# Five engines, one loop: the first chunk of the next body's turn, copy and dense mask moved to the end of the body before it

## The chip, the cores and the metric

The kernel runs on one core of a Trainium2 chip. Five engines work side by side, each with its own stream of instructions: TensorE (PE, with its weight loads as PEld), VectorE (DVE), ScalarE (ACT), GpSimd (POOL) and SyncE (SP, which here only issues DMAs). They meet through semaphores alone. The metric is the device time of one execution in microseconds, the median of several runs; less is better.

## The reference

Four graph stages run one after the other on 100000 nodes with 64 features and 25000 edges sorted by destination. Each adds its result to x and normalizes. The change touches the first stage alone, a graph U-net of six blocks with two message-passing layers each:

```python
def mp_block(bi, x, src, dst, ew, emask, n_nodes):
    for l in range(N_MP):                       # 2 layers, 6 blocks: 12 layers
        msg = jnp.where(emask[:, None], ew[:, None] * x[src], 0.0)
        agg = jax.ops.segment_sum(msg, dst, num_segments=n_nodes)
        h = jnp.concatenate([x, agg], axis=-1)
        h = jax.nn.relu(h @ W1[bi, l] + b1[bi, l])
        h = h @ W2[bi, l] + b2[bi, l]
        x = x + h
    return (x, ew)
```

Between the blocks the top half of the nodes by score is kept (twice) and later put back (twice); the kernel does this with masks and factors and doesn't move nodes.

## The kernel before

**Edge chunks.** The 25000 edges are padded to 49 chunks of 512 (ECH). The tile X holds, for each edge column, the features of its source node on partitions 0 to 63 and of its destination node on 64 to 127. A layer on one chunk is: gather the sums of the source (POOL, four indirect DMAs) and load those of the destination (SP) into the ring GA; *turn* them with four transposes into the PSUM bank pGA (PE, `turn`, L392 to L401); *copy* pGA to sGA (ACT, `layer_act_0`, L429 to L433); two products into pH, of X (L418) and of sGA (L419); relu into sH (ACT, L439); a product into pY (L427); the residual into X (DVE, L444). Where the next layer's sums can be made at once ("fused"), a running segment sum along the edges follows (DVE scan, L328), is transposed (PE, L348), copied (ACT, L359 or L362) and stored to a table in HBM (ACT issues the DMA, L366). The next layer's gathers read that table, so they wait until all its stores have landed.

**Bodies and runs.** A layer is a hardware loop (`Fori`, L766) over 7 bodies (BODIES) of 7 chunks (UN) that are written out, with an eighth step for what lags a chunk behind. Every engine has its own `body` (SP L930, POOL L1072, ACT L1141, PE L1314, DVE L1592), and `unet` (L757) builds the same order of layers for each: blocks 0 and 1 each with barriers and a top-k behind them, then blocks 2 to 4 in a hardware loop over the blocks (L777), and block 5 written out behind it. So there are 12 runs of 7 bodies. Ahead of each run stands `layer_start`, a wait for the layer's weights.

**Dense chunks.** Nodes that no edge touches need the two products and the residual only. In block 1 (layers 2 and 3) each chunk of a body takes two halves of a dense chunk along: a *dense mask* (DVE, `dense_dve_0`, L465) multiplies the loaded chunk by its factors, then come products (L474, L482), relu (L488), residual (L493), a store and a score (L594, L600, L602). In blocks 2 to 5 ("late") a dense chunk goes through all eight remaining layers within one body, one layer at each of the eight steps. This is a *chain*: the mask (DVE, `chain_begin`, L548) writes CX, and a step is a product into pDH or pSC (L554), a relu (L560), a product into pDY or pSE (L565) and a residual (L573); the last residual writes COUT, which ACT stores (`chain_store`, L584). Blocks 2 to 4 run two chains at once, h0 (pDH, pDY) and h1 (pSC, pSE); block 5 runs h0 alone. Block 0 ("first") takes no dense work along.

**Order at the seam of two bodies.** On each engine the order is the order in the code. PE: the last step's products, the transposes of the last sums (L348), the loop's branch, the turn of the next chunk 0 (L400), the products of the chains' first step (L554), then L418. ACT: the copies of the last sums (L362) and their store (L366), the chains' stores (L584), the branch, then the copy L433. DVE: the last residuals of h0 and h1 (L573), the branch, the masks of h0 and h1 (L548). L554 of a chain waits for its mask, L418 waits for the copy, the copy waits for the turn.

Of the kernel before, what the change touches and what calls it, by code (L numbers as in the profile page):

```python
# [60 lines left out]
def build(nc, x, src, dst, edge_attr, edge_weight, w1, b1, w2, b2, pool_w, r_w1, r_b1, r_w2, r_b2, out):  # L61
    with ExitStack() as ctx:
# [691 lines left out]
        block = ctx.enter_context(nc.Block())  # L754


        def unet(eng, summed, layer_start, body, top_k, bars, settle=None):  # L757

            def layers(b, fused, first=False, scored=False):
                for m in range(2):
                    layer_start(b, m)
                    with eng.Fori(0, BODIES) as kk:  # L766
                        body(b, m, kk, fused[m], first, scored)
            for b in range(2):
                summed(2 * b)
                layers(b, (True, False), first=b == 0, scored=True)  # L770
                if settle is not None:
                    settle(b)
                barrier(eng, bars + 2 * b)
                top_k(b)
                barrier(eng, bars + 2 * b + 1)
            summed(4)
            with eng.Fori(2, BLOCKS - 1) as b:  # L777
                layers(b, (True, True))
            layers(BLOCKS - 1, (True, False))
# [89 lines left out]
        def _(sp):  # L869
# [57 lines left out]
            sp.wait_ge(sp_in, 16 * (SP_PREP + 2))  # L927
            barrier(sp, 3)

            def body(b, m, kk, fused, first, scored):  # L930
                for u in range(UN):
                    own_rows(sp, 2 * b + m + 1, kk, u, TAB[m], 1)
                    if late(b):
                        if u in (0, 1) and u in chains(b):
                            chain_kinds_sp(sp, b, m, kk, u)
                        if u in (5, 6) and u - 5 in chains(b):
                            chain_sp(sp, b, m, kk, u - 5)
                    elif not first:
                        dense_sp(sp, b, m, kk, u, scored)
                    if fused:  # L940
                        sums_sp(sp, sums_behind(b, m), kk, u)
# [39 lines left out]
            def summed_sp(S):  # L981
                edge_bodies(sp, lambda kk, u: sums_sp(sp, sums(S), kk, u))
                if S == 4:
                    chain_weights(sp)
            unet(sp, summed_sp, layer_start, body, top_k, 4)

            hold(sp, dx_out[0], CH_OUT + 16 * 8 * BODIES)
            hold(sp, dx_out[1], CH_OUT + 16 * 6 * BODIES)
# [57 lines left out]
        def _(pool):  # L1046
# [22 lines left out]
            barrier(pool, 2)  # L1069
            barrier(pool, 3)  # L1070

            def body(b, m, kk, fused, first, scored):  # L1072
                for u in range(UN):
                    gather(pool, 2 * b + m + 1, 2 * b + m + 1, kk, u, [(lambda u, t: GA[:, u, t, 0, :], TAB[m], SUMI)])
            unet(pool, lambda S: None, lambda b, m: table_done(pool, 2 * b + m), body, lambda n: None, 4)
            barrier(pool, 8)
            table_done(pool, S_L1A)
            barrier(pool, 9)
# [35 lines left out]
        def _(act):  # L1114
# [23 lines left out]
            nc.scalar.activation(NMT[:, 1, :], LKG[:, :, 1], ACT.Sqrt).then_inc(from_act, 1)  # L1138
            barrier(act, 3)

            def body(b, m, kk, fused, first, scored):  # L1141
                L = 2 * b + m
                layer_act_0(act, L, kk, 0)
                if late(b):
                    for u in range(UN + 1):
                        for h in chains(b):
                            chain_act(act, b, m, kk, h, u)
                        if u < UN:
                            layer_act_1(act, L, kk, u)
                        if u + 1 < UN:  # L1150
                            layer_act_0(act, L, kk, u + 1)
                        if u > 0 and fused:
                            sums_act(act, sums_behind(b, m), kk, u - 1, TAB[1 - m])
                    for h in chains(b):
                        chain_store(act, b, m, kk, h)
                    return
                for u in range(UN + 1):
                    if u < UN and not first:
                        dense_act(act, b, m, kk, u, 0)
                    if u > 0:  # L1160
                        if not first:
                            dense_act(act, b, m, kk, u - 1, 1)
                        if scored and m == 1:
                            edge_scores_act(act, b, kk, u - 1)
                    if u < UN:
                        layer_act_1(act, L, kk, u)
                    if u + 1 < UN:
                        layer_act_0(act, L, kk, u + 1)
                    if u > 0:
                        if fused:  # L1170
                            sums_act(act, sums_behind(b, m), kk, u - 1, TAB[1 - m])
                        if not first:
                            dense_store(act, b, m, kk, u - 1)
                        if scored and not first:
                            dense_scores_act(act, b, m, kk, u - 1)

            def layer_start(b, m):
                hold(act, w_in, weights_count(b, m))

            def settle(n):  # L1180
# [1 line left out]
                    hold(act, dx_out[u], 32 * BODIES * (n + 1))  # L1182
                hold(act, sc_out, 16 * DCH * (n + 1))
                hold(act, se_out, 16 * ECH * (n + 1))
            unet(act, lambda S: edge_bodies(act, lambda kk, u: sums_act(act, sums(S), kk, u, TAB[0])), layer_start, body, lambda n: None, 4, settle)
# [61 lines left out]
        def _(pe):  # L1247
# [63 lines left out]
            def layer_start(b, m):  # L1311
                hold(pe, w_in, weights_count(b, m))

            def body(b, m, kk, fused, first, scored):  # L1314
                L = 2 * b + m
                turn(pe, L + 1, kk, 0)
                if late(b):
                    for u in range(UN + 1):
                        for h in chains(b):
                            chain_pe_1(pe, b, m, kk, h, u)  # L1320
                        if u < UN:
                            layer_pe_1(pe, L, kk, u)
                        for h in chains(b):
                            chain_pe_2(pe, b, m, kk, h, u)
                        if u < UN:
                            layer_pe_2(pe, L, kk, u)
                        if u + 1 < UN:
                            turn(pe, L + 1, kk, u + 1)
                        if u > 0 and fused:
                            sums_pe(pe, sums_behind(b, m), kk, u - 1)  # L1330
                    return
                for u in range(UN + 1):
                    if u < UN and not first:
                        dense_pe_1(pe, b, m, kk, u, 0)
                    if u > 0:
                        if not first:
                            dense_pe_1(pe, b, m, kk, u - 1, 1)
                        if scored and m == 1:
                            edge_scores_pe(pe, b, kk, u - 1)
                    if u < UN:  # L1340
                        layer_pe_1(pe, L, kk, u)
                        if not first:
                            dense_pe_2(pe, b, m, kk, u, 0, scored)
                    if u > 0 and not first:
                        dense_pe_2(pe, b, m, kk, u - 1, 1, scored)
                    if first and u + 1 < UN:
                        turn(pe, L + 1, kk, u + 1)
                    if u < UN:
                        layer_pe_2(pe, L, kk, u, b if scored and m == 1 else None)
                    if not first and u + 1 < UN:  # L1350
                        turn(pe, L + 1, kk, u + 1)
                    if u > 0:
                        if fused:
                            sums_pe(pe, sums_behind(b, m), kk, u - 1)
                        if scored and not first:
                            dense_scores_pe(pe, b, m, kk, u - 1)

            def add_up(h):

# [3 lines left out]
            def top_k(n):  # L1363
# [9 lines left out]
                if n == 1:  # L1373
# [6 lines left out]
            unet(pe, lambda S: edge_bodies(pe, lambda kk, u: sums_pe(pe, sums(S), kk, u)), layer_start, body, top_k, 4)  # L1380
# [52 lines left out]
        def _(v):  # L1433
# [155 lines left out]
            def layer_start(b, m):  # L1589
                hold(v, w_in, weights_count(b, m))  # L1590

            def body(b, m, kk, fused, first, scored):  # L1592
                L = 2 * b + m
                if late(b):
                    for h in chains(b):
                        chain_begin(v, b, m, kk, h)
                    for u in range(UN + 1):
                        for h in chains(b):
                            chain_dve(v, b, m, kk, h, u)
                        if u < UN:  # L1600
                            layer_dve(v, L, kk, u)
                            if fused:
                                sums_dve(v, sums_behind(b, m), kk, u, updated=(x_updated, L * ECH))
                    return
                if not first:
                    dense_dve_0(v, b, m, kk, 0)
                for u in range(UN + 1):
                    if u < UN and not first:
                        dense_dve(v, b, m, kk, u, 0)
# [4 lines left out]
                    if u < UN:  # L1614
                        layer_dve(v, L, kk, u)
                        if fused:
                            sums_dve(v, sums_behind(b, m), kk, u, updated=(x_updated, L * ECH))

            def ready(h):
                v.sem_inc(to_pe, 1)  # L1620
# [69 lines left out]
                link(tt(F_, M_, S_, ALU.mult))  # L1690
                v.sem_inc(to_sp, 1)

            unet(v, lambda S: sums_dve_alone(v, sums(S)), layer_start, body, top_k, 4)
            barrier(v, 8)


# [69 lines left out]
```

## Time and profile before

| | |
|---|---|
| three runs | 9242.02 to 9245.17 us, median 9244.36 us |
| the profiled execution | 9223.3 us, of which 9221.5 us are the span from first to last instruction |
| busy in the span | PE 6706.2, DVE 4571.2, POOL 4421.9, ACT 3096.5 us |
| mean granted TensorE clock | 0.859 of full speed |
| copies L433 of layers 0 and 1 | first at 1301.5, last at 1922.9 us |
| copies L433 of layers 2 and 3 | first at 2253.9, last at 3121.0 us |
| copies L433 of layers 4 to 11 | first at 3571.6, last at 6588.7 us |

The copy L433 runs once for every chunk of every layer (588 times), so its times mark the twelve layers. In the rows below, a timeline row gives the start, the time (both in us), the engine and the line; "x2" is two instructions in one row, and the brackets say how long the engine had been idle and what ended that. A row of a DMA's issue is marked SPq or ACTq: the time is that of the issue, not of the transfer.

### The profile page before, as it was taken

How to read it: one execution, taken by the hardware profiler on the slowest of the kernel's cores; microseconds unless marked ns; L12 is line 12 of the kernel's file. 1: busy time of each engine (PE TensorE's matmuls, PEld its weight loads, DVE VectorE, ACT ScalarE, POOL GpSimd, SP SyncE). 2: the span in 40 equal slices, each digit the busy share in tenths (PEclk: the TensorE clock that was granted, in tenths of full speed). 3: DMA queues.
4: the chain of work that ended last, by engine and by line, in shares of the span. 5: the costliest groups of instructions: out<-in, count | busy, mean ns of one | idle time of the engine just before them, and what ended most of it. 6: DMA issues, size and time to landing. Idle time of an engine off the chain costs nothing.

```text
span 9221.5 us, 126984 instructions
## 1 busy us (share of the span) xinstructions
PE 6706.2 (73%) x23020; PEld 3323.8 (36%) x23020; DVE 4571.2 (50%) x7132; ACT 3096.5 (34%) x6766; POOL 4421.9 (48%) x5110
## 2 busy tenths in 40 slices
PE   5777757733999616999999999998843457666973
PEld 1222223212333213444444444433432343345652
DVE  6622243146543476666667666653452452037652
ACT  0033322211334203444444444443320234335751
POOL 0277736611544103554646555476325367631556
PEclk9899878966999857999999999999865569987985
DMA  0144433205553205454445445543332544334541
GB/s 21 48 131 130 129 92 71 47 18 154 161 147 117 64 16 158 105 130 131 108 112 140 115 106 129 130 112 83 82 75 63 135 116 120 94 115 148 178 124 41
DMA packets 1469557, 967.25 MB, mean 105 GB/s; under 512 B 1042924, under 2 KB 1170518, under 8 KB 1469184
## 3 DMA queue, kind: packets, MB, share of 16 engines
q1 hardware_dynamic: 792472, 560.64, 21.2%
q10 hardware_dynamic: 551498, 270.96, 10.1%
q0 software_dynamic: 125440, 134.09, 7.2%
q8 instruction: 43, 0.70, 0.0%
q14 instruction: 104, 0.85, 0.0%
HBM read 680.27 MB, written 292.73 MB: 106 GB/s over the span
## 4 chain that ended last, share of the span: by engine, by line
PE 48%; issue 17%; POOL 14%; DVE 8%; DMA 4%; ACT 3%; SPq 2%; ACTq 2%; POOLq 1%; DVEq 1%
POOL SCR L385 10%; PE pH L418 5%; PE pY L427 5%; PE pH L419 5%; PE pDY L565 4%; PE pDH L554 4%; PE pSE L565 3%; PE pSC L554 2%; PE pGA L400 2%; DMA SCR<-sums,IST 2%; PE pA L348 2%; DVE SA L328 2%; POOL LKR L385 2%; POOL out L1106 1%; PE pDY L482 1%
## 5 line engine op out<-in xcount | busy, mean ns | idle before, releaser
L385 POOL DMA_INDIRECT SCR<-sums,IST x2744 | 2794.2, 1018 | 1220.4 <-issue 645.3
L380 POOL COPY IST<-SUMI 128x4 int32 x784 | 211.7, 270 | 2215.0 <-DMA sums<-SAT 1445.8
L348 PE MATMUL pA<-IDENT,SA 64*128 64x64 f32 x3528 | 470.2, 266 | 589.7 <-DVE SA L328 400.9
L573 DVE SCALAR_TENSOR_TENSOR SCR<-pDY,SCR 128x512 f32<-128x512 f32 x448 | 336.3, 751 | 963.1 <-PE pDY L565 963.1
L400 PE MATMUL pGA<-IDENT,SCR 128*128 128x128 f32 x2940 | 497.5, 297 | 414.1 <-DMA SCR<-sums,IST 280.8
L433 ACT ACTIVATE sGA<-pGA 128x512 f32<-128x512 f32 x588 | 350.8, 597 | 1252.7 <-PE pGA L400 1065.4
L444 DVE SCALAR_TENSOR_TENSOR X<-pY,WED,X 128x512 f32 x588 | 440.3, 749 | 575.7 <-PE pY L427 575.5
L418 PE MATMUL pH<-X,WED 128*128 x1176 | 644.5, 630 | 64.3 <-ACT sGA L433 64.3
L348 PEld LDWEIGHTS pA<-IDENT,SA 64*128 64x128 f32 x3528 | 343.2, 165 | 905.7 <-issue 905.7
L400 PEld LDWEIGHTS pGA<-IDENT,SCR 128*128 128x128 f32 x2940 | 382.8, 152 | 778.7 <-issue 775.8
L427 PE MATMUL pY<-sH,WED 128*128 128x512 f32 x1176 | 627.0, 615 | 27.6 <-ACT sH L439 27.5
L419 PE MATMUL pH<-sGA,WED 128*128 128x512 f32 x1176 | 611.3, 602 | 0.0
L439 ACT ACTIVATE sH<-pH,WED 128x512 f32<-128x512 f32 x588 | 404.2, 687 | 571.6 <-PE pH L419 571.6
L328 DVE TENSOR_TENSOR_SCAN SA<-SCR,SA,X 64x512 f32<-64x512 bf16 x343 | 437.2, 1275 | 310.3 <-ACT X L1207 246.1
L328 DVE TENSOR_TENSOR_SCAN SA<-SK,SA,ZT 64x512 f32<-64x512 bf16 x392 | 500.5, 1277 | 87.7 <-DVE ZT L320 87.7
L493 DVE SCALAR_TENSOR_TENSOR SCR<-pDY,WDD,SCR 128x512 f32<-128x512 f32 x196 | 147.1, 751 | 785.8 <-PE pDY L482 782.1
L554 PE MATMUL pDH<-SCR 128*128 128x512 f32 x896 | 502.0, 642 | 39.6 <-DVE SCR L548 38.8
L359 ACT ACTIVATE SAT<-pA 128x256 f32<-128x256 f32 x343 | 130.8, 381 | 1123.8 <-PE pA L348 1122.3
L565 PE MATMUL pDY<-sDH,SCR 128*128 128x512 f32 x896 | 465.1, 601 | 45.3 <-ACT sDH L560 45.2
L385 POOL DMA_INDIRECT SCR<-sums_and_attrs,IST x392 | 385.0, 982 | 171.8 <-issue 89.4
L385 POOL DMA_INDIRECT SCR<-in_x,IST x392 | 372.9, 951 | 144.9 <-issue 104.2
L560 ACT ACTIVATE sDH<-pDH,SCR 128x512 f32<-128x512 f32 x448 | 307.6, 687 | 272.0 <-ACT SAT L362 209.2
(276 smaller groups left out, 12070.9 us busy)
## 6 DMA issues: line engine op xcount, KB each, us to landing
SCR<-edge_factors SPq DMA_DIRECT2D x980, 128.0 KB
SCR<-dense_and_x_cols SPq DMA_DIRECT2D x394, 256.0 KB, 2.7
dense_and_x_cols<-SCR ACTq DMA_DIRECT2D x392, 256.0 KB, 2.8
sums<-SAT ACTq DMA_DIRECT2D x735, 128.0 KB, 2.4
SCR<-sums SPq DMA_DIRECT2D x735, 128.0 KB
SCR<-dense_factors SPq DMA_DIRECT2D x396, 128.0 KB, 3.1
SCR<-sums,IST POOLq DMA_INDIRECT x2744
SK<-keep_row SPq DMA_DIRECT2D x539, 64.0 KB
```

The costliest lines, as they stand in the source:

```text
L328: nc.vector.tensor_tensor_scan(SA[0:C, SLOT[u], :], factors(p, u)[0][0:C, :], data, SA[0:C, SLOT[u - 1], COLS - 1:COLS], ALU.mult, ALU.add ...
L348: ins = nc.tensor.transpose(pA[:, t * C:(t + 1) * C], SA[0:C, SLOT[u], t * P:(t + 1) * P], IDENT[0:C, 0:C])
L385: pool.indirect_dma_start(dest(u, t), None, table, bass.IndirectOffsetOnAxis(IST[:, u, n, t:t + 1], 0)).then_inc(rows_in[u], 16)
L400: ins = nc.tensor.transpose(pGA[:, t * P:(t + 1) * P], GA[:, u, t, :, :].rearrange("p g f -> p (g f)"), IDENT[:, :])
L418: nc.tensor.matmul(pH[:, :], WE[:, 0, :], X[:, cols(kk, u)], start=True, stop=False)
L419: nc.tensor.matmul(pH[:, :], WE[:, 1, :], sGA[:, :], start=False, stop=True).then_inc(eh_ready, 1)
L427: nc.tensor.matmul(pY[:, :], WE[:, 2, :], sH[:, :], start=True, stop=True).then_inc(ey_ready, 1)
L433: nc.scalar.activation(sGA[:, :], pGA[:, :], ACT.Copy).then_inc(pga_free, 1)
L439: nc.scalar.activation(sH[:, :], pH[:, :], ACT.Relu, bias=BE[:, 0:1]).then_inc(eh_relu, 1)
L444: nc.vector.scalar_tensor_tensor(out=X[:, cols(kk, u)], in0=pY[:, :], scalar=BE[:, 1:2], in1=X[:, cols(kk, u)], op0=ALU.add, op1=ALU.add). ...
L554: nc.tensor.matmul(PDH[h][:, :], CW[:, s, 0:P], CX[:, h, :], start=True, stop=True).then_inc(dh_ready[h], 1)
L565: nc.tensor.matmul(PDY[h][:, :], CW[:, s, P:2 * P], SDH[h][:, :], start=True, stop=True).then_inc(dy_ready[h], 1)
```

## The change

A body no longer begins with the turn, the copy and the mask of its own chunk 0. The first ones come from a new `begin(b)`, ahead of each run of blocks, and every body ends with those of the next body's chunk 0 (`ahead`). On ACT the copy then stands before the chains' stores, on DVE the mask of chain h0 stands between the last residuals of h0 and h1; the mask of h1 still begins a body. The last body of a layer turns the first chunk of the next layer in the same way, before the loop is left. Where no layer follows directly (the second layers of blocks 0, 1 and 5) the loop runs six times and the seventh body is written out behind it without that end. SP and POOL take the new arguments and keep their order, apart from the written-out bodies.

```diff
-        def unet(eng, summed, layer_start, body, top_k, bars, settle=None):
+        def unet(eng, summed, layer_start, begin, body, top_k, bars, settle=None):
             def layers(b, fused, first=False, scored=False):
+                alone = isinstance(b, int) and b in (0, 1, BLOCKS - 1)
                 for m in range(2):
                     layer_start(b, m)
-                    with eng.Fori(0, BODIES) as kk:
-                        body(b, m, kk, fused[m], first, scored)
+                    last = alone and m == 1
+                    with eng.Fori(0, BODIES - 1 if last else BODIES) as kk:
+                        body(b, m, kk, fused[m], first, scored, True)
+                    if last:
+                        body(b, m, BODIES - 1, fused[m], first, scored, False)
             for b in range(2):
                 summed(2 * b)
+                begin(b)
                 layers(b, (True, False), first=b == 0, scored=True)
...
             summed(4)
+            begin(2)
             with eng.Fori(2, BLOCKS - 1) as b:
...
# ScalarE
                 L = 2 * b + m
-                layer_act_0(act, L, kk, 0)
                 if late(b):
...
+                    if ahead:
+                        layer_act_0(act, L, kk + 1, 0)
                     for h in chains(b):
                         chain_store(act, b, m, kk, h)
                     return
...
                         if scored and not first:
                             dense_scores_act(act, b, m, kk, u - 1)
+                if ahead:
+                    layer_act_0(act, L, kk + 1, 0)
...
# TensorE
                 L = 2 * b + m
-                turn(pe, L + 1, kk, 0)
...
                             sums_pe(pe, sums_behind(b, m), kk, u - 1)
+                    if ahead:
+                        turn(pe, L + 1, kk + 1, 0)
                     return
...
                             dense_scores_pe(pe, b, m, kk, u - 1)
+                if ahead:
+                    turn(pe, L + 1, kk + 1, 0)
...
# VectorE
                 if late(b):
-                    for h in chains(b):
+                    for h in chains(b)[1:]:
                         chain_begin(v, b, m, kk, h)
                     for u in range(UN + 1):
                         for h in chains(b):
                             chain_dve(v, b, m, kk, h, u)
+                            if u == UN and h == 0 and ahead:
+                                chain_begin(v, b, m, kk + 1, 0)
...
-                if not first:
-                    dense_dve_0(v, b, m, kk, 0)
...
+                if ahead and not first:
+                    dense_dve_0(v, b, m, kk + 1, 0)
+
+            def begin(b):
+                if late(b):
+                    chain_begin(v, b, 0, 0, 0)
+                elif b > 0:
+                    dense_dve_0(v, b, 0, 0, 0)
```

The `begin` of PE is `turn(pe, 2 * b + 1, 0, 0)`, that of ACT `layer_act_0(act, 2 * b, 0, 0)`; SP and POOL have none.

## Rows read from the trace of the kernel before

**Rows 1.** PE's waits, layers 4 to 9: total us, times, longest us

```profile
PE pGA L400 <- DMA SCR<-sums,IST: 74.0, 6, 12.7
PE pH L418 <- ACT sGA L433: 29.4, 36, 0.9
PE pDH L554 <- DVE SCR L548: 26.4, 36, 0.8
```

**Rows 2.** Timeline of PE at one seam of layer 4

```profile
3681.86 0.66 PE L400 MATMUL pGA<-IDENT,SCR 128*128 128x128 f32 x4
3683.26 1.12 PE L554 MATMUL pDH<-SCR 128*128 128x512 f32 x2 [0.75 <-DVE SCR L548]
3684.22 1.02 PE L554 MATMUL pSC<-SCR 128*128 128x512 f32 x2
3686.02 1.12 PE L418 MATMUL pH<-X,WED 128*128 x2 [0.78 <-ACT sGA L433]
3687.84 0.59 PE L565 MATMUL pDY<-sDH,SCR 128*128 128x512 f32 x1
```

**Rows 3.** Timeline of ACT at the same seam

```profile
3683.18 0.38 ACTq L366 DMA_DIRECT2D sums<-SAT  x1
3683.80 0.88 ACTq L584 DMA_DIRECT2D dense_and_x_cols<-SCR  x2
3685.27 0.60 ACT L433 ACTIVATE sGA<-pGA 128x512 f32<-128x512 f32 x1 [2.26 <-issue]
3685.76 0.68 ACT L560 ACTIVATE sDH<-pDH,SCR 128x512 f32<-128x512 f32 x1
```

**Rows 4.** Timeline of DVE at the same seam

```profile
3680.72 0.75 DVE L573 SCALAR_TENSOR_TENSOR SCR<-pDY,SCR 128x512 f32<-128x512 f32 x1 [0.98 <-PE pDY L565]
3681.65 0.75 DVE L573 SCALAR_TENSOR_TENSOR SCR<-pSE,SCR 128x512 f32<-128x512 f32 x1 [0.18 <-PE pSE L565]
3682.43 1.29 DVE L548 TENSOR_TENSOR SCR<-SCR 128x512 f32<-128x512 f32 x2
```

**Rows 5.** PE's sequencer there: loop's end (L766) to the next body's first instruction (L246)

```profile
L766 PEldq ALU_OP  x1: 32/32/32, 3680.4 to 3680.4; - x1
...
L246 PEldq ALU_OP  x1: 36/36/36, 3681.0 to 3681.0; - x1
```

**Rows 6.** Timeline of SP: the load of the next body's chain h0

```profile
3654.04 0.35 SPq L526 DMA_DIRECT2D SCR<-dense_and_x_cols  x1
```

**Rows 7.** A late body, and layer 5's first body: length; busy of PE, PEld, DVE, ACT, POOL

```profile
3629.71:3685.27 55.56, 53.40 (x162) 24.93 (x162) 34.75 (x43) 25.15 (x58) 39.74 (x46) 1.00 0.44 113
3973.01:4030.52 57.51, 55.70 (x166) 25.73 (x165) 39.53 (x50) 25.48 (x58) 41.12 (x44) 0.99 0.55 139
```

**Rows 8.** Timeline of ACT and of PE at one seam of layer 10

```profile
6121.34 0.38 ACTq L366 DMA_DIRECT2D sums<-SAT  x1
...
6122.82 0.60 ACT L433 ACTIVATE sGA<-pGA 128x512 f32<-128x512 f32 x1 [1.65 <-issue]
...
6123.66 1.12 PE L418 MATMUL pH<-X,WED 128*128 x2 [1.14 <-ACT sGA L433]
```

**Rows 9.** PE's waits, layer 11

```profile
PE pDH L554 <- DVE SCR L548: 7.7, 6, 1.3
```

**Rows 10.** Timeline of ACT at one seam of layer 3

```profile
2880.77 0.24 ACTq L602 DMA_DIRECT2D dense_scores<-CT  x1
2881.53 0.60 ACT L433 ACTIVATE sGA<-pGA 128x512 f32<-128x512 f32 x1 [0.93 <-ACT CT L600]
```

**Rows 11.** PE's sequencer between layers 4 and 5: from the loop's end to layer 5's first instruction

```profile
L766 PEldq ALU_OP  x1: 32/32/32, 3958.1 to 3958.1; - x1
...
L246 PEldq ALU_OP  x1: 32/32/32, 3958.9 to 3958.9; - x1
```

**Rows 12.** ACT's sequencer at the jump back of the loop over blocks, layers 5 to 6

```profile
L777 ACTq COMPARE_BRANCH  x1: 45/45/45, 4364.1 to 4364.1; - x1
L777 ACTq FUSED_REGOPS  x1: 55/55/55, 4367.0 to 4367.0; - x1
```

More of the change, by code:

```diff
@@ L928, in _, with body @@
             barrier(sp, 3)
-            def body(b, m, kk, fused, first, scored):
+            def body(b, m, kk, fused, first, scored, ahead):
                 for u in range(UN):
@@ L984, in summed_sp @@
                     chain_weights(sp)
-            unet(sp, summed_sp, layer_start, body, top_k, 4)
+            unet(sp, summed_sp, layer_start, lambda b: None, body, top_k, 4)
             hold(sp, dx_out[0], CH_OUT + 16 * 8 * BODIES)
@@ L1070, in _, with body @@
             barrier(pool, 3)
-            def body(b, m, kk, fused, first, scored):
+            def body(b, m, kk, fused, first, scored, ahead):
                 for u in range(UN):
                     gather(pool, 2 * b + m + 1, 2 * b + m + 1, kk, u, [(lambda u, t: GA[:, u, t, 0, :], TAB[m], SUMI)])
-            unet(pool, lambda S: None, lambda b, m: table_done(pool, 2 * b + m), body, lambda n: None, 4)
+            unet(pool, lambda S: None, lambda b, m: table_done(pool, 2 * b + m), lambda b: None, body, lambda n: None, 4)
             barrier(pool, 8)
@@ L1139, in _, with body @@
             barrier(act, 3)
-            def body(b, m, kk, fused, first, scored):
+            def body(b, m, kk, fused, first, scored, ahead):
                 L = 2 * b + m
-                layer_act_0(act, L, kk, 0)
                 if late(b):
@@ L1184, in settle @@
                 hold(act, se_out, 16 * ECH * (n + 1))
-            unet(act, lambda S: edge_bodies(act, lambda kk, u: sums_act(act, sums(S), kk, u, TAB[0])), layer_start, body, lambda n: None, 4, settle)
+            unet(act, lambda S: edge_bodies(act, lambda kk, u: sums_act(act, sums(S), kk, u, TAB[0])), layer_start,
+                 lambda b: layer_act_0(act, 2 * b, 0, 0), body, lambda n: None, 4, settle)
             barrier(act, 8)
@@ L1312, in layer_start, with body @@
                 hold(pe, w_in, weights_count(b, m))
-            def body(b, m, kk, fused, first, scored):
+            def body(b, m, kk, fused, first, scored, ahead):
                 L = 2 * b + m
-                turn(pe, L + 1, kk, 0)
                 if late(b):
@@ L1379, in top_k @@
                     ins.then_inc(from_pe, 1)
-            unet(pe, lambda S: edge_bodies(pe, lambda kk, u: sums_pe(pe, sums(S), kk, u)), layer_start, body, top_k, 4)
+            unet(pe, lambda S: edge_bodies(pe, lambda kk, u: sums_pe(pe, sums(S), kk, u)), layer_start,
+                 lambda b: turn(pe, 2 * b + 1, 0, 0), body, top_k, 4)
             barrier(pe, 8)
@@ L1590, in layer_start, with body @@
                 hold(v, w_in, weights_count(b, m))
-            def body(b, m, kk, fused, first, scored):
+            def body(b, m, kk, fused, first, scored, ahead):
                 L = 2 * b + m
                 if late(b):
-                    for h in chains(b):
+                    for h in chains(b)[1:]:
                         chain_begin(v, b, m, kk, h)
@@ L1691, in top_k @@
                 v.sem_inc(to_sp, 1)
-            unet(v, lambda S: sums_dve_alone(v, sums(S)), layer_start, body, top_k, 4)
+            unet(v, lambda S: sums_dve_alone(v, sums(S)), layer_start, begin, body, top_k, 4)
             barrier(v, 8)
```

## The prediction

> **What bounds the kernel now.** First the page's engine table and the copies' times: PE is busy 6706 of 9221 us and layers 4 to 11 take 3017 us, a third of the span, so a change at the seams of bodies is worth most there. Second the windows: one late body is 55.56 us long with PE busy 53.40, at a granted clock of 0.99, so 2.4 GHz; ACT has 25.15, DVE 34.75, POOL 39.74 [rows 7]. PE sets the pace, and what can be won in a body is what PE waits. Third PE's waits by releaser: in layers 4 to 9 it waits 29.4 us for the copy sGA and 26.4 us for the dense mask, 36 times each, which is six seams in each of six layers; six long waits for the transposes' input are layer starts, where the table must land [rows 1]. Both seam waits lie on the path, since nothing else lets PE go on. Fourth the timelines of one seam show why. PE's turn ends at 3682.5, and its next instruction, pDH, starts at 3683.26 after 0.75 us of waiting for the mask [rows 2]. The masks stand behind both last residuals on DVE: h0's residual 3680.72 to 3681.47, h1's 3681.65 to 3682.40, both masks 3682.43 to 3683.72 [rows 4]. The copy stands behind the issue of the sums' store (to 3683.56) and of two chain stores (3683.80 to 3684.68), then the branch, and starts at 3685.27 [rows 3]; therefore pH starts only at 3686.02, after another 0.78 us [rows 2]. PE's own loop end costs 0.6 us (3680.4 to 3681.0), which its queued matmuls cover [rows 5].
>
> **The change part by part.**
>
> *Two chains (layers 4 to 9).* The copy goes ahead of the two store issues and the branch. ACT is free at 3683.56 and the turn is done by then, so the copy runs from about 3683.7 to 3684.3, 1.6 us earlier [rows 2, 3]. The mask of h0 goes ahead of h1's last residual: it starts at about 3681.55 and, at half of 1.29, ends at 3682.2; h1's residual (0.75) then ends at 3683.0 and h1's mask, behind the branch, at 3683.7 to 3683.9, as now [rows 4]. So pDH can start at 3682.4, when the turn is through, and pSC must wait for h1's mask until 3683.9 to 4.05, where now it starts at 3684.22 [rows 2]. What is late next is thus h1's mask: of the mask wait, most moves from pDH to pSC and only 0.2 to 0.3 us go. Behind pSC comes pH without a wait, 0.96 later (the step from pDH to pSC): 3684.85 to 3685.0 instead of 3686.02, a gain of 1.0 to 1.15; a pair behind a stall steps 0.96 where one in the stream steps 0.86 (L418 and L419 take 1.82 together, 3686.02 to 3687.84 [rows 2]), which can give 0.1 more. I take 1.15: 36 x 1.15 = 41.4 us. The bounds are 36 x 0.78 = 28 (the copy's wait alone) and 29.4 + 26.4 = 55.8, with that 0.1 also 59.4 [rows 1].
>
> What is queued behind the moved copy: the two chain stores (0.88) and the branch (0.59, the rest of the copy's idle 2.26 behind the issue), then the first relu of h0. From a copy that ends at 3684.3 that is about 3685.8; the product pDY, which reads that relu, starts at 3687.84 now and about 1.15 earlier after the change, so 3686.7 [rows 2, 3]. The relu lasts 0.68, so it is in time by 0.2 to 0.3 us. That is thin, and it is a rival below. h0's mask overwrites CX one residual early, and its input is the load that SP issued at 3654.04, 27 us ahead; no wait is added there [rows 6]. SP's and POOL's order stays.
>
> *One chain (layers 10 and 11).* In layer 10 the mask already follows the last residual directly. The copy waits behind the sums' store (6121.72) and starts at 6122.82; PE waits 1.14 us for it [rows 8]. After the change it starts at about 6121.85, 0.95 earlier: 6 x 0.95 = 5.7 us, bound 6 x 1.14 = 6.8. In layer 11 (no sums, no store before the copy) PE waits for the mask, 7.7 us in six seams [rows 9], and that mask keeps its place but for the branch: 0, with 6 x 0.95 as the other end.
>
> *Layers 0 to 3.* In layers 2 and 3 the copy starts at 2881.53, 0.93 us after its engine's last activation, and the last DMA issue ends at 2881.01 [rows 10]; only the branch goes, 0.35 of those 0.52 us after a usual gap of 0.17: 12 x 0.35 = 4.2 us. Layer 1 has the same order without dense work: 6 x 0.35 = 2.1. In layer 0 the gathers pace the bodies; I take 1, between 0 and 3.
>
> *What it costs.* The first turn and copy of a layer now stand ahead of the loop's exit and of the wait for weights, 9 times (layers followed directly by another). PE then takes its exit (0.8 us from 3958.1 to 3958.9 [rows 11]) with a turn already queued, where now the exit falls into the wait for the table, up to 12.7 us long [rows 1]: between 0 and 9 x 0.8 = 7.2, I take 4. On ACT the stores of the last chains now stand behind a copy that waits for the next table, so they are issued some 12 us later; their only reader is the load of a later body, and COUT is written again a body (55 us) later, so nobody waits. The three written-out bodies execute new code once: 0 to 3 us each, I take 1 in all, for layer 5's first body, after a loop's exit into other code, takes 57.51 where a usual one takes 55.56, and that includes its start behind the table [rows 7].
>
> *Sum.* 41.4 + 5.7 + 4.2 + 2.1 + 1.0 = 54.4; less 4 and 1 leaves 49.4. The profiled execution goes from 9223.3 to 9173.9. It lies 21 us (0.23%) under the median of the runs, 9244.36, so the median goes to 9195.
>
> **The rivals.**
>
> *A, less: the relu becomes late.* If the two stores take their 0.88 us and the branch 0.59 in full behind a copy that PE released later than I think, the first relu is 0.4 us late at each seam: 36 x 0.4 = 14.4 back, 9209. For it: the thin slack above. Against: the stores' issue needs no PE.
>
> *B, more: both waits vanish.* If h1's mask is in time as well, because DVE's branch no longer lies before the first mask, the gain is 59.4 in place of 41.4: 9177. Against: DVE works without a gap from 3681.65 to 3683.72, and the same three operations remain to be done [rows 4].
>
> *C, nothing: the body is paced by another.* If POOL's gathers of the next sums bind, or the turn itself waits for its gather at the end of the body, the seam shortens and the next chunk waits instead: about 9243. For it: POOL is busy 39.74 of 55.56 us [rows 7]. Against: that leaves 15.8 us, fourteen times the gain at a seam.
>
> *D, slower: code that isn't there.* At the jump back of the loop over blocks ACT stands still from 4364.1 to 4367.0, 2.85 us [rows 12]. If each of the nine exits and each of the seven stretches of the three written-out bodies stops the path like that, the price is (9 + 21) x 2.85 = 86 us against 54.4 won: 9276, slower. It decides from 19 such stalls. Against: PE's exit between layers 4 and 5 takes 0.8 us [rows 11], and layer 5's first body is only 1.95 us longer than a usual one [rows 7]; that body, too, is seven steps of code that runs for the first time. The Trainium skill says in "Runtime: NRT & Kernel Launch", section "Instruction fetch mechanics", that a taken branch to code outside the fetched window has to fetch it before it goes on, while straight code is fetched ahead. ACT's jump agrees with that rule; by it the exits and written-out bodies, which are straight code, would cost nothing, and fewer jumps back (three less) would gain a little.
>
> **How the numbers follow.** Forecast 9195, chance 0.63; A 9209, 0.15; B 9177, 0.08; C 9243, 0.09; D 9276, 0.05. About 0.2%, 18.5 us, is what a measurement of this kernel can tell from no change, so "faster" means below 9225.9: forecast, A and B, 0.86; same 0.09; slower 0.05. The range takes in the forecast with its bounds, A and B: low 9176 (B, rounded down), high 9222: 28 for the seams instead of 41.4 (+13), half of the gain of layers 0 to 3 (+4), the exits at 7.2 and the written-out bodies at 9 (+11). C and D, 0.14, stay out.
>
> **What would show each step.** In layers 4 to 9 PE's wait for sGA at L418 is gone; the wait for the mask has moved from pDH to pSC and is some 0.5 to 0.9 us long; a late body is 54.4 us long instead of 55.56; in layer 10 the wait of 1.14 has shrunk to 0.2. The first body of each late layer is longer by 0.4 to 0.8 us. In the written-out bodies no engine's sequencer stands still. The prediction is wrong if PE waits anew for the relu behind the stores (A), if pDH and pSC follow each other without a wait (B), if the first or second turn or product of a body takes over the wait (C), or if stops of 2 to 3 us without a releaser stand at the exits or in the written-out bodies (D).

## The result and the profile after

The changed kernel takes **9165.95 us** (four executions, 9164.27 to 9167.98), the kernel before 9243.19: a ratio of 0.992 with a 95% interval of 0.9904 to 0.9935, so 77 us faster (60 to 89). I had forecast 9195, 49 us faster, and a range from 9176 to 9222: the direction held, and so did the account of what a seam waits for; the size did not, and the time lies 10 us below the range. The profiled execution takes 9165.91 us.

The page of the changed kernel, its span and busy times:

```profile
span 9164.1 us, 126684 instructions
PE 6693.5 (73%) x23020; PEld 3315.5 (36%) x23020; DVE 4568.1 (50%) x7132; ACT 3097.6 (34%) x6766; POOL 4422.6 (48%) x5110
```

The counts are those of before and the busy times nearly so (PE has 12.7 us less, of the 57 us that the span lost); most of what went is idle time of PE. PE's waits in layers 4 to 9 of the changed kernel (total us, times, longest), which answer to [rows 1]:

```profile
PE pGA L400 <- DMA SCR<-sums,IST: 73.5, 6, 12.5
PE pDY L565 <- ACT sDH L560: 26.8, 42, 0.7
PE pSC L554 <- DVE SCR L548: 10.0, 36, 0.3
```

The copy's wait (29.4 us) is gone, the mask's (26.4) has moved from pDH to pSC and is 10.0. One seam of layer 4, PE, then ACT, then DVE, which answers to [rows 2 to 4]:

```profile
3664.08 0.66 PE L400 MATMUL pGA<-IDENT,SCR 128*128 128x128 f32 x4
3664.68 1.12 PE L554 MATMUL pDH<-SCR 128*128 128x512 f32 x2
3666.07 1.12 PE L554 MATMUL pSC<-SCR 128*128 128x512 f32 x2 [0.28 <-DVE SCR L548]
3667.03 1.02 PE L418 MATMUL pH<-X,WED 128*128 x2
3667.89 1.02 PE L419 MATMUL pH<-sGA,WED 128*128 128x512 f32 x2
3668.75 1.02 PE L565 MATMUL pDY<-sDH,SCR 128*128 128x512 f32 x2
...
3666.03 0.60 ACT L433 ACTIVATE sGA<-pGA 128x512 f32<-128x512 f32 x1 [0.79 <-ACT SAT L362]
3666.26 0.88 ACTq L584 DMA_DIRECT2D dense_and_x_cols<-SCR  x2
3667.75 0.69 ACT L560 ACTIVATE sDH<-pDH,SCR 128x512 f32<-128x512 f32 x1 [1.12 <-issue]
...
3662.94 0.75 DVE L573 SCALAR_TENSOR_TENSOR SCR<-pDY,SCR 128x512 f32<-128x512 f32 x1 [0.98 <-PE pDY L565]
3663.84 0.69 DVE L548 TENSOR_TENSOR SCR<-SCR 128x512 f32<-128x512 f32 x1
3664.45 0.74 DVE L573 SCALAR_TENSOR_TENSOR SCR<-pSE,SCR 128x512 f32<-128x512 f32 x1
3665.33 0.69 DVE L548 TENSOR_TENSOR SCR<-SCR 128x512 f32<-128x512 f32 x1
```

Counted from h0's last residual, pH starts 4.09 us later (3662.94 to 3667.03) where it was 5.30. On DVE h0's residual, its mask, h1's residual and its mask are now one run with gaps of 0.15 us at most, and pSC waits for its end. The windows of a late body and of layer 5's first body (length; busy of PE, PEld, DVE, ACT, POOL; granted clock), as in [rows 7]:

```profile
3611.78:3666.03 54.25, 53.34 (x162) 24.92 (x162) 34.72 (x43) 25.20 (x59) 38.70 (x46) 1.00 0.47 115
3949.04:4005.22 56.18, 55.29 (x164) 25.65 (x164) 39.59 (x50) 25.37 (x58) 39.48 (x45) 0.98 0.56 143
```

By the times of the copies L433, the stretches stand so in two profiled executions of each kernel (the second ones are the runs e0 and a1 below):

| stretch | forecast gain | before | changed | mean gain |
|---|---|---|---|---|
| up to layer 0's first copy | 0 | 1301.5, 1300.5 | 1298.8, 1299.1 | 2.0 |
| layer 0 | 1.0 | 320.8, 321.2 | 318.4, 317.3 | 3.2 |
| layer 1, first to last copy | 2.1 | 300.5, 307.0 | 298.0, 298.0 | 5.8 |
| layer 1 to 2, with a top-k | 0 | 331.1, 331.6 | 327.2, 327.4 | 4.1 |
| layers 2 and 3 | 4.2 | 867.1, 868.9 | 862.1, 862.2 | 5.8 |
| layer 3 to 4, with a top-k | 0 | 450.6, 454.6 | 450.4, 450.3 | 2.2 |
| layers 4 to 9 | 38.7 | 2412.6, 2413.8 | 2363.9, 2364.0 | 49.3 |
| layers 10 and 11 | 4.4 | 604.5, 610.1 | 603.3, 599.9 | 5.7 |
| behind the U-net | 0 | 2632.8, 2633.6 | 2642.0, 2632.4 | -4 |

Of the forecast's 4 us for the exits 2.7 are taken off in the row of layers 4 to 9 and 1.3 in that of layers 10 and 11 (two of the three exits behind these 1.3 lie in layer 0 and in layers 2 and 3); its 1 us for the written-out bodies is not in the table.

### The profile page after: what moved, and what is told of

Same layout as the page of the kernel before. It is cut to its first block, busy times and chain, and to the rows that moved or that the text cites. A ratio compares the mean times of both kernels' runs of the same rounds, so it can differ in the third digit from the quotient of the medians.

```text
span 9164.1 us, 126684 instructions
## 1 busy us (share of the span) xinstructions
PE 6693.5 (73%) x23020; PEld 3315.5 (36%) x23020; DVE 4568.1 (50%) x7132; ACT 3097.6 (34%) x6766; POOL 4422.6 (48%) x5110
## 4 chain that ended last, share of the span: by engine, by line
PE 48%; issue 17%; POOL 14%; DVE 9%; DMA 4%; ACT 3%; SPq 2%; ACTq 1%; DVEq 1%; POOLq 1%
POOL SCR L385 10%; PE pH L418 5%; PE pY L427 5%; PE pH L419 5%; PE pDY L565 4%; PE pDH L554 4%; PE pSC L554 3%; PE pSE L565 3%; PE pGA L400 2%; PE pA L348 2%; DMA SCR<-sums,IST 2%; DVE SA L328 2%; POOL LKR L385 2%; POOL out L1112 1%; PE pDY L482 1%
## 5 line engine op out<-in xcount | busy, mean ns | idle before, releaser
L380 POOL COPY IST<-SUMI 128x4 int32 (+1 forms) x784 | 208.5, 266 | 2157.2 <-DMA sums<-SAT 1424.1
L433 ACT ACTIVATE sGA<-pGA 128x512 f32<-128x512 f32 x588 | 350.9, 597 | 1180.9 <-PE pGA L400 1078.1
L444 DVE SCALAR_TENSOR_TENSOR X<-pY,WED,X 128x512 f32 (+1 forms) x588 | 440.5, 749 | 570.7 <-PE pY L427 570.6
L418 PE MATMUL pH<-X,WED 128*128 (+1 forms) x1176 | 638.4, 625 | 25.2 <-ACT sGA L433 25.1
```

Of the source, the lines that this page charges most:

```text
L418: nc.tensor.matmul(pH[:, :], WE[:, 0, :], X[:, cols(kk, u)], start=True, stop=False)
L433: nc.scalar.activation(sGA[:, :], pGA[:, :], ACT.Copy).then_inc(pga_free, 1)
L444: nc.vector.scalar_tensor_tensor(out=X[:, cols(kk, u)], in0=pY[:, :], scalar=BE[:, 1:2], in1=X[:, cols(kk, u)], op0=ALU.add, op1=ALU.add). ...
```

## The experiments

**What one execution is worth.** e0 is the kernel before and a1 the changed kernel, both unchanged.

> The kernel before, unchanged, for what its own executions differ by. The forecast was made against one profiled execution of 9223.3 us and lifted by the 21 us that it lies below the median of the others. Theory O (that distance is a property of the profiling): the profiled execution lies again some 20 us below the timed ones. Theory N (one execution differs from another by that much): no such distance, and the difference lies in the stages behind the U-net or in layers 0 to 3, while layers 4 to 9 take 2412 to 2413 us each time.

> The changed kernel, unchanged, for what its own executions differ by, as was done for the kernel before. Layers 4 to 9 take 2363 to 2365 us again; if what differs between executions of the kernel before (9226 to 9255 us) lies in the layers that gathers pace, the executions here differ too, by some 10 us.

e0: 9238.7 us (9225.9 to 9247.6), its profiled execution 9243.2. a1: 9157.9 (9152.3 to 9169.1), profiled 9152.3. So theory N holds: executions of one kernel differ by 17 to 22 us, in the layers that gathers pace (layer 1: 300.5 and 307.0; layer 10: 304.8 and 309.6) and in the tail, and layers 4 to 9 repeat within 1.2 and 0.1 us. The 9223.3 us that my sum was made against was a low execution. The lift by 21 us was right, but two traces set side by side give anything from 57 us (the first pair) to 91 (the second).

**The copy alone, the mask alone.** e1 puts all masks back at the start of the body, e2 all copies.

```diff
# e1: VectorE of the changed kernel
-                    for h in chains(b)[1:]:
+                    for h in chains(b):
                         chain_begin(v, b, m, kk, h)
...
-                            if u == UN and h == 0 and ahead:
-                                chain_begin(v, b, m, kk + 1, 0)
...
# e2: ScalarE of the changed kernel
                 L = 2 * b + m
+                layer_act_0(act, L, kk, 0)
...
-                    if ahead:
-                        layer_act_0(act, L, kk + 1, 0)
...
```

> Turn, copy, peel as in the change; every dense mask back at the start of its body. Theory S (the two waits lie one behind the other on PE's path, and the copy's is the last of them): PE's wait of 0.75 us for the mask stays at each seam of layers 4 to 9, pSC follows pDH without a wait, and pH follows pSC after 0.96 instead of 1.80; with 0.1 for pH's second pair that is 0.94 per seam, a late body of 54.6 us and about 34 to 36 us of the 48.7 us that layers 4 to 9 won. Rival P (the two parts add up, each worth its own wait): 29.4 us, a late body of 54.75. Rival M (the mask is the part that pays): under 13 us, a late body of 55.2 or more.

> Turn, masks and peel as in the change; every copy back at the start of its body, behind the chain stores and the branch. Theory S: pDH and pSC start earlier, but pH still starts with the copy, so layers 4 to 9 win 0 (within 4 us), a late body stays at 55.5 and PE's wait for the copy grows from 0.78 to about 1.2 to 1.5 us. Rival P: the mask's own wait is won, 26.4 us, a late body of 54.8. Rival M: more than 35 us.

PE's waits in layers 4 to 9, of e1:

```profile
PE pDH L554 <- DVE SCR L548: 28.3, 36, 0.9
PE pDY L565 <- ACT sDH L560: 26.7, 42, 0.7
```

and of e2:

```profile
PE pH L418 <- ACT sGA L433: 37.8, 36, 1.1
PE pSC L554 <- DVE SCR L548: 10.0, 36, 0.3
```

e1 takes 9173.7 us (0.9923 of before, 0.991 to 0.9937). Its bodies are 54.63 us in layer 4, as theory S has it, and layers 4 to 9 take 2374.9, 38 less than the mean before. e2 takes 9229.5 us (0.9986, 0.9977 to 0.9995): layers 4 to 9 take 2411.5, a body 55.54. The mask's wait shrank by 16 us and the copy's grew by 8 (less than the 1.2 us per seam that I expected: 1.05), and the body did not get shorter. Alone they bring 38 and 2, together 49 (the written-out bodies are in all three): the waits lie one behind the other, and what stands first pays only once the last has gone. The whole of e2 is still 11 us faster than before. It holds the three written-out bodies, which by themselves bring 14 (e3, next), so its masks bring nothing that can be told. In layers 2 and 3 it is the copy, too, that pays: 866.8 us with the copies put back (e2) and 866.6 with the written-out bodies alone (e3), but 862.4 with the masks put back (e1).

**The bodies written out.** e3 is the kernel before with only the three last bodies written out.

```diff
+                alone = isinstance(b, int) and b in (0, 1, BLOCKS - 1)
...
-                    with eng.Fori(0, BODIES) as kk:
+                    last = alone and m == 1
+                    with eng.Fori(0, BODIES - 1 if last else BODIES) as kk:
                         body(b, m, kk, fused[m], first, scored)
+                    if last:
+                        body(b, m, BODIES - 1, fused[m], first, scored)
```

> The kernel before, with only the last bodies of layers 1, 3 and 11 written out behind a loop of six. My forecast took this at a cost of 1 us. Theory I (instructions are fetched late, up to 2.85 us for each of 21 stretches): up to 60 us slower, stops of 2 to 3 us in those bodies. Theory C (a written-out body knows its addresses when it is compiled): in layers 1 and 11 the written-out body has a pitch of 5.8 and 5.0 us where the loop's has 5.89 and 5.10, as in the changed kernel, 0.5 us won in each, nothing in layer 3, no stops; the whole within 2 us of before.

9225.9 us against 9240.2: 0.9982 (0.9973 to 0.9991), 8 to 25 us faster. Theory I is out, and C with its 2 us misses too. In its trace the gain stands where nobody had changed a line: in the top-k, and in layers 5, 7 and 9, whose six seams take 91.5, 91.4 and 91.8 us instead of 92.2 to 92.3. Three runs take it apart. e6 writes out layer 11's last body alone, behind all of that; e8 and e10 write out those of layers 1 and 3 on one engine alone:

```diff
# e6
+                alone = isinstance(b, int) and b == BLOCKS - 1
# e8 (e10: nc.scalar)
+                alone = isinstance(b, int) and b in (0, 1) and eng is nc.vector
```

> The kernel before with only the last body of layer 11 written out. The kernel with all three written out was 14 us faster than before (8 to 25), where I had taken them at 1 us of cost; in its trace the loop over bits in the top-k, which nobody changed, steps 3.03 us where it stepped 3.17 and 3.13, in 17 and 31 rounds. Theory PL (what counts is where the loops lie in the stream of instructions, and a written-out body moves the code behind it): here nothing ahead of layer 11 has moved, so the loops of the top-k step 3.17 and 3.13 again, the seams of layers 5, 7 and 9 are 15.3 us long again and layers 4 to 9 take 2412 to 2414 us; the written-out body has a pitch of 5.0; the whole is 0 to 5 us faster than before. Theory W (it is the written-out bodies themselves): the top-k as in the kernel with three, or a third of the 14 us from layer 11 on.

> The kernel before with the last bodies of layers 1 and 3 written out on VectorE alone; the four other engines keep their loops of seven, so only VectorE's stream of instructions is longer there. Theory PL (where a loop lies in its engine's stream decides what its jump back costs): the two slow loops of the top-k step 3.03 us instead of 3.17 and 3.13, 2.4 and 3.3 us, while the seams of layers 5, 7 and 9, whose extra 0.1 us stands on ScalarE, stay at 15.3 to 15.4 us each (92.2 to 92.4 us for six). Together 4 to 8 us faster than before. Theory W (the bodies written out on all engines are what pays): the top-k as before.

> The same on ScalarE alone. Theory PL: the loops of the top-k step 3.17 and 3.13 us as before, the six seams of layers 5, 7 and 9 come down from 92.2 to 91.4 us each, 2 to 3 us in all for the kernel. Theory W: neither moves.

The top-k's loop over bits is the same code in all of them. Two successive rounds of its second loop, by the end of DVE's reduction, in the kernel before:

```profile
2067.50 0.08 DVE L1641 DVE_READ_ACCUMULATOR SCR<-SCR,T 98x1 f32 x1
...
2070.67 0.08 DVE L1641 DVE_READ_ACCUMULATOR SCR<-SCR,T 98x1 f32 x1
```

in e8:

```profile
2067.78 0.08 DVE L1645 DVE_READ_ACCUMULATOR SCR<-SCR,T 98x1 f32 x1
...
2070.81 0.08 DVE L1645 DVE_READ_ACCUMULATOR SCR<-SCR,T 98x1 f32 x1
```

and in e10:

```profile
2065.71 0.08 DVE L1645 DVE_READ_ACCUMULATOR SCR<-SCR,T 98x1 f32 x1
...
2068.87 0.08 DVE L1645 DVE_READ_ACCUMULATOR SCR<-SCR,T 98x1 f32 x1
```

3.17, 3.03 and 3.16 us. From the first to the last of its 18 rounds this loop takes 53.9 us before, in e6 and in e10, 51.5 in e3, e8 and the changed kernel; the fourth loop with 31 rounds 94.3 against 90.8. So moving VectorE's stream alone does it, 2.4 + 3.5 = 5.9 us. ScalarE's alone brings the other part: the six seams of layers 5, 7 and 9 take 91.5, 91.4 and 91.8 us in e10, and 92.3 to 92.5 in e6 and e8. In layer 5 the difference stands at the relu behind the store of chunk 5's sums, in the kernel before:

```profile
4190.39 0.39 ACTq L366 DMA_DIRECT2D sums<-SAT  x1
4191.04 0.69 ACT L560 ACTIVATE sDH<-pDH,SCR 128x512 f32<-128x512 f32 x1 [0.81 <-ACT SAT L362]
```

and in e10:

```profile
4191.15 0.40 ACTq L366 DMA_DIRECT2D sums<-SAT  x1
4191.73 0.69 ACT L560 ACTIVATE sDH<-pDH,SCR 128x512 f32<-128x512 f32 x1 [0.74 <-ACT SAT L362]
```

The whole kernels are 9240.0 (e6: 1.0, 0.9991 to 1.0009), 9233.4 (e8: 0.9995, 0.9986 to 1.0004) and 9232.9 us (e10: 0.9994, 0.9985 to 1.0003), each too near to before to be told from it by its time alone; the steps in the traces are what separates them.

**The stores, the second mask.** Both are edits of the changed kernel:

```diff
# e4: ScalarE
-                    if ahead:
-                        layer_act_0(act, L, kk + 1, 0)
                     for h in chains(b):
                         chain_store(act, b, m, kk, h)
+                    if ahead:
+                        layer_act_0(act, L, kk + 1, 0)
# e5: VectorE
-                    for h in chains(b)[1:]:
-                        chain_begin(v, b, m, kk, h)
...
-                            if u == UN and h == 0 and ahead:
-                                chain_begin(v, b, m, kk + 1, 0)
+                            if u == UN and ahead:
+                                chain_begin(v, b, m, kk + 1, h)
...
```

> The changed kernel with the copy at a body's end behind the two chain stores instead of ahead of them; it still stands ahead of the branch. Theory S (the copy ends PE's waiting, so each DMA issue ahead of it counts): the copy starts about 1.0 us later (two issues of 0.44), pH starts 0.6 us later than in the changed kernel (there 0.4 us lie between the copy's end and pH), a late body is 54.85 us instead of 54.25 and layers 4 to 9 give back about 22 us; in layer 10 up to 0.5 per seam. Rival B (the branch, not the stores, was what held the copy): less than 5 us slower than the changed kernel.

> The changed kernel with the mask of chain h1 also at the end of the body, right behind h1's last residual and ahead of DVE's branch. Theory S: in the changed kernel pSC waits 0.28 us per seam for that mask, which starts 0.14 us behind h1's residual; 0.1 us of that is DVE's branch, so pSC starts 0.1 earlier, a late body is 54.15 us and layers 4 to 9 win 3 to 4 us more. Rival Z: the branch is covered by DVE's queue, the mask starts no earlier, 0. Rival W: the whole wait of 0.28 goes, 10 us.

A seam of e4, ACT and PE:

```profile
3674.34 0.88 ACTq L584 DMA_DIRECT2D dense_and_x_cols<-SCR  x2
3675.47 0.60 ACT L433 ACTIVATE sGA<-pGA 128x512 f32<-128x512 f32 x1 [1.92 <-issue]
...
3676.22 1.12 PE L418 MATMUL pH<-X,WED 128*128 x2 [0.70 <-ACT sGA L433]
```

e4 takes 9200.8 us (0.9957, 0.9942 to 0.9972), layers 4 to 9 2395.9: 32 given back, where I expected 22. Counted from pDH's start, the stores hold the copy by 1.13 us (1.35 to 2.48). pH starts 0.15 behind the end of a late copy, so of the 0.40 us that lie between them in the changed kernel only 0.25 was slack, and a pair of matmuls behind a stall steps 0.1 more: 1.13 - 0.25 + 0.1 = 0.98 per seam, a body of 55.21 instead of 54.25. So of the 1.3 us that a seam won, 0.96 hang on the two issues of the stores, and the 0.34 that e4 still wins on the branch: e2, where the copy stands behind the branch as well, has a body of 55.54. e5 takes 9160.7 us (0.9917, 0.9902 to 0.9933); a body is 54.15, the wait for the mask 6.3 us instead of 10.0, layers 4 to 9 2361.0: 3 us, as theory S has it.

**The wait that is left.** e7 moves ScalarE's relus of the last step ahead of the sums of chunk 5; e9 is e7 with e5's edit.

```diff
-                        if u > 0 and fused:
-                            sums_act(act, sums_behind(b, m), kk, u - 1, TAB[1 - m])
+                        for w in (() if not fused else (UN - 2, UN - 1) if u == UN else (u - 1,) if 0 < u < UN - 1 else ()):
+                            sums_act(act, sums_behind(b, m), kk, w, TAB[1 - m])
```

> The changed kernel with one more move on ScalarE: in the last of a late body's eight steps the chains' relus go ahead of the copy and the store issue of the sums of chunk 5. The changed kernel still has 26.8 us of waits of pDY for the relu of h0, 42 of 0.63 us, and that relu stands behind those two. Theory S (the relu ends the wait): the relu starts 0.6 us earlier, the wait shrinks to 0.1 or less, a late body is 53.65 us instead of 54.25 and layers 4 to 9 win 20 to 25 us more; the sums' copy is 1.2 us later, which the transposes of chunk 6 don't feel. Rival V (PE then waits for pA, whose copy is late, or DVE for the residuals): under 8 us, a new wait at the transposes of the sums.

> The changed kernel with both further moves, the relus ahead of the sums of chunk 5 and both masks ahead of VectorE's branch. Theory S (the waits left at the seam are the relu's and the mask's, and they add up): layers 4 to 9 take 2337 us, 3 less than with the relus alone, the whole 3 us faster than the 9130.5 us of that one. Rival: with the relus earlier PE comes to pSC no earlier than the mask and the wait for it only grows, 0.

PE's waits in layers 4 to 9 of e7:

```profile
PE pGA L400 <- DMA SCR<-sums,IST: 72.9, 6, 12.4
PE pSC L554 <- DVE SCR L548: 4.7, 18, 0.3
...
PE pDY L565 <- ACT sDH L560: 0.5, 1, 0.5
```

e7 takes **9130.5 us**, 0.9886 of before (0.9871 to 0.9901), and beats both kernels. The relu's wait of 26.8 us is 0.5, layers 4 to 9 take 2339.9 us, 24.0 less than the changed kernel, a body 53.54 in layer 4 and 53.9 in layer 5. e9 takes 2336.8 there, 3.2 less again; the whole, 9131.1 us, can't be told from e7.

## Why the prediction was right and where it was wrong

**Right: what bounds a seam, and what is late next.** The copy's wait was the last on the path and is gone; the mask's wait moved to pSC; POOL's gathers didn't come to bind (38.70 us busy of 54.25) [rows 7], so not rival C. The relu behind the stores ends at 3668.44 and pDY starts at 3668.75, in time by 0.3 us, so not rival A. The waits didn't both vanish, so not rival B. The relu's wait of 26.8 us is none of the change's: it stood in the kernel before, in the view of [rows 1]:

```profile
PE pDY L565 <- ACT sDH L560: 29.0, 42, 0.9
```

**Too small: "I take 1.15: 36 x 1.15 = 41.4".** A seam brought 1.31 us in layers 4, 6 and 8 and 1.40 in layers 5, 7 and 9, so 18 x 1.31 + 18 x 1.40 = 48.8. pH came at 4.09 us behind h0's residual, where I had 4.13 to 4.28: I allowed 0.15 to 0.2 us between a mask's end and its matmul, and the row has 0.05 (3666.02 to 3666.07). That is 5.30 - 4.09 = 1.21, and the pair that no longer follows a stall gave the other 0.1, which I named and didn't add. The 0.1 more in the odd layers I could not have read from the one seam I looked at, which is in an even layer: it is ScalarE's stream that moved (e10). The moved wait is 0.28 us, not 0.5 to 0.9.

**Wrong: "The three written-out bodies execute new code once: 0 to 3 us each, I take 1 in all".** I asked what the bodies cost and never what the code behind them gains by lying elsewhere. They made the kernel 8 to 25 us faster (e3): 5.9 in the top-k (e8), 2.2 in the seams of layers 5, 7 and 9 (e10), 0.5 in layer 1's last body; the rest of e3's 14 us I can't place in single traces. In the written-out bodies the copies follow each other without a gap, at 5.79 us in layer 1, 8.74 in layer 3 and 5.0 to 5.4 in layer 11, so rival D's price was not paid there. The top-k was in no term of my sum, and the range had no end for it. By an estimate this is the step that took the time out of the range: e3's 14 us taken off the 77 leave 63, so 9180, which is inside. It takes the two gains to add up, and with e3's bounds of 8 and 25 it is 9174 to 9191, the first of which lies 2 us below the range.

The range was also drawn unevenly. Its high end adds up the misses of several terms (to 9223, where I wrote 9222), its low end has rival B alone. With the exits and the written-out bodies at 0 and layers 0, 10 and 11 at their own bounds it would have been 9163. The late body's granted clock is 1.00 in [rows 7], where I read the 0.99 of the row below it; nothing hangs on that.

**Wrong by 4 us: "between 0 and 9 x 0.8 = 7.2, I take 4" for the exits.** In sum layers 4 to 9 have next to nothing of it: from a layer's last copy to the next one's second the mean is 33.7 us before and 33.9 after. PE's sequencer at the end of layer 4, and its turn there:

```profile
L768 PEldq COMPARE_BRANCH  x1: 76/76/76, 3948.1 to 3948.1; - x1
L768 PEldq MOVE  x1: 29/29/29, 3948.4 to 3948.4; - x1
```

```profile
3947.92 1.08 PE L400 MATMUL pGA<-IDENT,SCR 128*128 128x128 f32 x4 [12.54 <-DMA SCR<-sums,IST]
3948.89 2.07 PE L554 MATMUL pDH<-SCR 128*128 128x512 f32 x2
```

Behind the wait of 12.54 us the granted clock is 0.50, 1.2 GHz, for these first matmuls (the window's columns are as in [rows 7], the clock is the seventh):

```profile
3947.92:3949.92 2.00, 2.00 (x6) 1.21 (x7) 0.00 (x0) 0.60 (x1) 1.39 (x3) 0.50 0.65 176
```

So the turn takes 1.08 us instead of 0.66, and the exit is over by then. The loop over blocks is the exception: ScalarE's jump back, 2.9 us, now stands behind the copy:

```profile
L783 ACTq COMPARE_BRANCH  x1: 45/45/45, 4343.9 to 4343.9; - x1
L783 ACTq FUSED_REGOPS  x1: 55/55/55, 4346.8 to 4346.8; - x1
```

It is hidden still: the relu behind it starts at 4347.29 and the product that reads it at 4348.38. PE's own jump back is not. Behind the turn of layer 6 PE stands still for 0.40 us, behind that of layer 8 for 0.23, which is a wait that the kernel before doesn't have:

```profile
PE pDH L554 <- issue: 0.6, 2, 0.4
```

```profile
4340.88 1.09 PE L400 MATMUL pGA<-IDENT,SCR 128*128 128x128 f32 x4 [11.95 <-DMA SCR<-sums,IST]
4342.36 2.07 PE L554 MATMUL pDH<-SCR 128*128 128x512 f32 x2 [0.40 <-issue]
```

The first interval of layers 6 and 8, from their first copy to the second, is 9.6 us, that of layers 7 and 9 is 8.1. Most of that difference is the clock: it stays at 0.50 for 6.5 and 6.6 us from the start of the turn in layers 6 and 8, for 4.2 and 4.1 in layers 7 and 9 and for 3.5 in layer 5. Before it was 4.2 and 5.4 in layers 6 and 8, 5.3 and 5.9 in layers 7 and 9, so one kind of layer lost what the other won. What decides when the clock rises, no run here shows. Layer 6 after 4 us:

```profile
4344.88:4346.88 2.00, 2.00 (x4) 0.77 (x3) 0.00 (x0) 0.00 (x0) 1.41 (x2) 0.50 0.20 54
```

**Layers 10 and 11.** Layer 10's steady seams lost 0.95 us (12.31 to 11.36 from copy to copy), as forecast. In layer 11 I took 0 and the body became 0.15 us longer (40.33 to 40.48): the mask, now directly behind its residual, starts 0.25 us after its end where it was 0.14.

```profile
6367.16 0.75 DVE L573 SCALAR_TENSOR_TENSOR SCR<-pDY,SCR 128x512 f32<-128x512 f32 x1 [1.96 <-PE pDY L565]
6368.16 0.69 DVE L548 TENSOR_TENSOR SCR<-SCR 128x512 f32<-128x512 f32 x1 [0.26 <-DVE SCR L573]
```

**Layers 0 to 3** were forecast at 7.3 us and gave about 15, of which some 3 are layer 1's spread from execution to execution (300.5 and 307.0). The steady seams of layers 1 and 3 lost 0.33 and 0.32 us (10.88 to 10.55 and 15.85 to 15.53 from copy to copy), close to the 0.35 that I took. The rest is not taken apart.

## What to carry to other kernels

Of waits in a row on one engine's path the last one's removal pays first, and the others pay only with it: read the order from a timeline, cost the seam from one fixed event to the next engine's start, and read a seam of every kind of layer. An edit that lengthens the code moves every loop behind it; give that a term of its own with both signs, and test it by moving one engine's stream. Make the sum against two profiled executions where the kernel has stretches that gathers pace, and look for the next wait in the same view when the first is gone: here it was worth another 24 us in layers 4 to 9 alone.

## What the runs showed of the hardware that was not expected

What a loop's round costs changed with the code that stands ahead of it in the engine's stream: 3.17 or 3.03 us, 3.13 or 3.03 us for the same instructions on VectorE, and 0.1 us per body on ScalarE. The second loop of the top-k steps 3.17 us in the four traces whose VectorE code ahead of it is that of the kernel before (before, e0, e6, e10) and 3.03 in the ten others. That the loops' place does it, and nothing else in the longer stream, is argued from that. The Trainium skill says in "Runtime: NRT & Kernel Launch", section "Instruction fetch mechanics", that instructions come in blocks of 16 KiB and that crossing from one to the next is mostly hidden; the measured 0.10 to 0.14 us per round are not hidden, if such a crossing is what they are, which no run here shows.

A body that is written out is also quicker by itself: its chunks in layer 1 follow each other at 5.79 us instead of 5.89, and with VectorE alone written out (e8) at 5.77. So the 0.1 us lies on VectorE. The residual L444 in the changed kernel, in a body of the loop:

```profile
L444 DVEq FUSED_REGOPS  x7: 65/69/69, 1844.3 to 1879.6; - x7
L444 DVE SCALAR_TENSOR_TENSOR X<-pY,WED,X x7: 749/751/751, 1844.4 to 1879.7; 128x512 f32 x7
```

and its timeline, first in the loop, then in the written-out body:

```profile
1850.29 0.75 DVE L444 SCALAR_TENSOR_TENSOR X<-pY,WED,X 128x512 f32 x1 [5.14 <-PE pY L427]
...
1904.93 0.75 DVE L444 SCALAR_TENSOR_TENSOR X<-pY,WED,X 128x512 f32<-128x512 f32 x1 [5.04 <-PE pY L427]
```

In the loop an instruction on registers (FUSED_REGOPS, 65 to 69 ns) stands directly ahead of each residual; in the written-out body there is none, and the idle time ahead of the residual is 5.04 us instead of 5.14. That this instruction is the 0.1 us fits both numbers, but no run tests it by itself.
